# Statistics copies moved from VectorE to ScalarE, reflection in two strided copies, and a new table of steps

### Which function is being tuned?

```python
# x: (8, 32, 512, 512) f32; gn: 16 groups of 2 channels
x = x + blur5x5(gn(x), pad="reflect")        # separable Gaussian, per channel
q = round(clip(gn(x) * 128, -127, 127))      # input scale 2**-7
qw = round(clip(w / s_w, -127, 127))         # w: (32, 32, 3, 3), s_w a power of two
x = x + (-sum over (c, kh, kw) of |q_patch - qw[f, c, kh, kw]|) / 128   # pad 1, stride 1
```

### Which lines change?

ScalarE instead of VectorE copies the column sum (step 52) and x's mean (now step 60) out of `scal`; the mean has a semaphore of its own, `mean_copied`, and `copied1` now counts only the variance in the loop. The four reflected columns of each tile are written by two copies with a stride instead of four. x1's variance is copied at step 130, the centre made at 128, quantisation is at 138 and the clip at 142; the makers of some features and other steps are set anew. The numbers of D and A features in each half stay the same.

```diff
--- before.py
+++ after.py
@@ -40,14 +40,14 @@
 
 
 PREP_MAKERS = (
-    "DDADDDDADDDADDDDDDADDDDADADDADDDDDDA",
-    "DDADDADDDDDDDADADDDADDADDDDDDADDDDDA",
-    "DDDADDDADDADDDDDDADDDDDADADADDDDADDD",
-    "ADDDDADDDDDDDAADDDDDDDAADDDADDDDDDDA",
-    "DADDDADDDADDDDADDDDADADDDDADDDDADDDA",
+    "DDDADDDADDADDDDDDADDDDDAADDDADDDDDDA",
+    "DDADDADDDDDDDADDADDADDADDDDDDADDDDDD",
+    "AADDDDDDADADDDDDDADDADDDDADADDDDADDD",
+    "DDADDADDDDDDDAADDDDDDADADDDADDDDDDDA",
+    "DADDDADDDADDDADDDDDADADDDDADDDDDADDA",
     "DDDDDDADADDDDADDADDDDDDAADDDDDADDDDA",
-    "DDDDADDDADDDDADADDDDADDADDDDDADDDDAD",
-    "DADDDDDDADDDDDDADDADDDADDDDADADDDDAD",
+    "DDADDDDDDDAADDDADDDDDADADDDDDDDADDAD",
+    "DADDDDDDDDDADDDADDADDDADDDDADADDDDAD",
 )
 LATE_MAKERS = (
     "DDDADDDADDDDADDDADDDADDDDADDDADDDADD",
@@ -301,7 +301,7 @@
         x_loaded, x_early_loaded = sem("x_loaded"), [sem("x_early_%d_loaded" % b) for b in range(EARLY_HOMES)]
         reflected, halo_loaded = sem("reflected"), (sem("halo_first_loaded"), sem("halo_second_loaded"))
         wide_step, wide_ready = sem("wide_step"), sem("wide_ready")
-        cols_summed, cols_copied = sem("cols_summed"), sem("cols_copied")
+        cols_summed, cols_copied, mean_copied = sem("cols_summed"), sem("cols_copied"), sem("mean_copied")
         x_seen, x1_seen, act_step = sem("x_seen"), sem("x1_seen"), sem("act_step")
         sum1, sum2, copied1, copied2 = sem("sum1"), sem("sum2"), sem("copied1"), sem("copied2")
         spread1, spread2, coefs1_ready, coefs2_ready = sem("spread1"), sem("spread2"), sem("coefs1_ready"), sem("coefs2_ready")
@@ -328,22 +328,22 @@
 
         FINISH_AT = 0
         EVICT_AT = 8
-        S_STEPS = (112, 113, 115, 120, 121, 123, 131, 134, 139)
+        S_STEPS = (110, 112, 115, 120, 121, 123, 131, 134, 142)
         S_HI_STEP = 8
         S_TAKE_STEP = 7
-        S_LO_STEP = 13
+        S_LO_STEP = 11
         MEAN_STEPS = (52, 71, 113, 124)
-        COPY_STEPS = (56, 75, 122, 127)
-        CENTRE_STEP = 133
-        BLUR_STEPS = (1, 1, 4, 5, 6, 9, 15, 17, 20, 20, 25, 26, 27, 29, 32, 34, 42, 43, 44, 49, 49, 52, 53, 54, 59, 63, 64, 65, 65, 68,
-            68, 68, 69, 77, 79, 80, 81, 83, 84, 87, 89, 89, 91, 91, 98, 100, 101, 104)
-        X1_STEPS = (26, 50, 63, 85, 95, 111)
-        QUANTISE_STEP = 136
-        CLIP_STEP = 139
-        COL_STEPS = (12, 14, 14, 14, 14, 15, 16, 17, 18, 20, 21, 23, 27, 27, 28, 30, 33, 34, 34, 37, 38, 39, 41, 41, 42, 42, 42, 45, 46,
+        COPY_STEPS = (60, 75, 122, 130)
+        CENTRE_STEP = 128
+        BLUR_STEPS = (1, 1, 4, 4, 5, 9, 15, 17, 20, 20, 25, 26, 29, 29, 32, 34, 42, 43, 44, 49, 49, 52, 53, 55, 60, 64, 65, 66, 66, 68,
+            68, 68, 70, 79, 79, 80, 81, 83, 83, 87, 89, 89, 91, 91, 98, 99, 100, 104)
+        X1_STEPS = (24, 50, 63, 85, 95, 111)
+        QUANTISE_STEP = 138
+        CLIP_STEP = 142
+        COL_STEPS = (12, 14, 14, 14, 14, 15, 16, 17, 20, 20, 21, 23, 27, 27, 28, 30, 32, 33, 34, 37, 38, 39, 41, 41, 42, 42, 42, 45, 46,
             47, 47, 48)
         COLS_COPY_STEP = 52
-        REFLECT_STEP = 48
+        REFLECT_STEP = 47
         X_SQUARE_STEP = 68
         X1_SQUARE_STEP = 113
 
@@ -368,7 +368,7 @@
                     sync.dma_start(to[10 + 2 * s:12 + 2 * s, 0:3, :], rows_of[p][0:2, t + 1:t + 4, s:s + W]).then_inc(halo_loaded[ch], 16)
 
             def halo_first(g, p, blurred_before):
-                wait_counted(sync, reflected, 4 * g + 4)
+                wait_counted(sync, reflected, 2 * g + 2)
                 if blurred_before is not None:
                     wait_counted(sync, tile_blurred, blurred_before)
                 load_halo(p, 0, halo)
@@ -526,7 +526,8 @@
             coefs_x1 = [two(scale2, moment[:, 4:5], neg_half[:, :], ALU.pow), two(shift2, moment[:, 3:4], scale2, ALU.mult)]
 
             def loop_first_coefs(g, p, at):
-                wait_counted(pool, copied1, 2 * g + 2)
+                wait_counted(pool, mean_copied, g - AHEAD)
+                wait_counted(pool, copied1, g + (AHEAD + 2))
                 chain(at, coefs_x(p), coefs1_ready)
 
             def first_coefs(g, p, at):
@@ -580,8 +581,8 @@
                     act.wait_ge(x_early_loaded[p], 16 * (g // EARLY_HOMES) + 16)
                 else:
                     act.wait_ge(x_loaded, 16 * (g - AHEAD) + 16)
-                for dst, src in ((0, 4), (1, 3), (W + 2, W), (W + 3, W - 1)):
-                    nc.scalar.copy(rows_of[p][:, :, dst:dst + 1], rows_of[p][:, :, src:src + 1]).then_inc(reflected, 1)
+                nc.scalar.copy(rows_of[p][:, :, 0:W + 4:W + 3], rows_of[p][:, :, 4:W:W - 5]).then_inc(reflected, 1)
+                nc.scalar.copy(rows_of[p][:, :, 1:W + 3:W + 1], rows_of[p][:, :, 3:W + 1:W - 3]).then_inc(reflected, 1)
 
             def x_sum(g, p):
                 if g < AHEAD:
@@ -599,11 +600,21 @@
                 if isinstance(g, int):
                     act.wait_ge(act_step, 2 * g if g else 1)
                 else:
-                    act.wait_ge(copied1, 2 * g + 1)
+                    act.wait_ge(mean_copied, g - AHEAD)
                     act.wait_ge(q_stored, 32 * (g - 1))
                 mean = x_stats[:, 0:1] if isinstance(g, int) else moment[:, 0:1]
                 nc.scalar.activation(junk(g), rows_of[p][:, :, 2:2 + W], ACT.Square, bias=mean,
                                      accum_out=x_stats[:, 1:2]).then_inc(x_seen, 1)
+
+            def copy_cols(g):
+                act.wait_ge(cols_summed, g - AHEAD)
+                nc.scalar.mul(x_cols[:, :], scal[:, 4:5], -float(P) / GROUP_N).then_inc(cols_copied, 1)
+
+            def copy_mean(g):
+                act.wait_ge(sum1, 2 * g + 1)
+                act.wait_ge(coefs1_ready, g)
+                nc.scalar.mul(moment[:, 2:3], scal[:, 0:1], blur_sum)
+                nc.scalar.copy(moment[:, 0:1], scal[:, 0:1]).then_inc(mean_copied, 1)
 
             def x1_square(g, p):
                 act.wait_ge(x1_ready, 8 * g + 8)
@@ -670,6 +681,10 @@
                     x1_tiles(g, p, X1_STEPS.index(step))
                 if step == REFLECT_STEP:
                     reflect(g + 1, 1 - p)
+                if step == COLS_COPY_STEP:
+                    copy_cols(g + 1)
+                if step == COPY_STEPS[0]:
+                    copy_mean(g + 1)
                 if step == X_SQUARE_STEP:
                     x_square(g + 1, 1 - p)
                 if step == X1_SQUARE_STEP:
@@ -767,10 +782,6 @@
                                             pick.rearrange("p (a f) -> p a f", a=1).broadcast_to([P, 2 * UNITS, FU]), ALU.mult))
             chained(nc.vector.tensor_reduce(bias[:, :, :].rearrange("p a u -> p (a u)"), picked, AX, ALU.add))
 
-            def copy_cols(g):
-                dve.wait_ge(cols_summed, g - AHEAD)
-                nc.vector.tensor_scalar(x_cols[:, :], scal[:, 4:5], -float(P) / GROUP_N, None, ALU.mult).then_inc(cols_copied, 1)
-
             def copy_sum(g, n):
                 dve.wait_ge(sum1 if n < 2 else sum2, 2 * g + n % 2 + 1)
                 if n == 0:
@@ -809,7 +820,7 @@
                 def ordered():
                     dve.wait_ge(wide_step, wide_steps[0])
 
-                dve.wait_ge(reflected, 4 * g + 4)
+                dve.wait_ge(reflected, 2 * g + 2)
                 if g > 1:
                     dve.wait_ge(tile_blurred, 8 * (g - 2) + (ch + 1) * BANDS)
                 if wide_steps[0]:
@@ -853,9 +864,7 @@
             clip_q(AHEAD - 1)
 
             def prep_step(g, p, step):
-                if step == COLS_COPY_STEP:
-                    copy_cols(g + 1)
-                if step in COPY_STEPS:
+                if step in COPY_STEPS[1:]:
                     which = COPY_STEPS.index(step)
                     copy_sum(g + 1 if which < 2 else g, which)
                 if step == CENTRE_STEP:
@@ -925,7 +934,7 @@
                 if n % 2 == 0:
                     pe.wait_ge(seen, g + 1)
                     if n == 2:
-                        pe.wait_ge(copied1, 2 * g + 4)
+                        pe.wait_ge(copied1, 2 * g + 4 if isinstance(g, int) else g + (AHEAD + 3))
                     elif not (isinstance(g, int) and g < 2):
                         pe.wait_ge(copied2, 2 * g - 2)
                     nc.tensor.matmul(scal[:, n:n + 1], mean_m, stats[:, 0:1], start=True, stop=True).then_inc(summed, 1)
@@ -941,7 +950,7 @@
                 dst = blurred[:, (i + 2) % BLUR_BANKS, :]
                 if n == 0:
                     pe.wait_ge(centre_ready, g + 1)
-                    pe.wait_ge(reflected, 4 * g + 4)
+                    pe.wait_ge(reflected, 2 * g + 2)
                 if s == 0 and i >= BLUR_BANKS:
                     pe.wait_ge(x1_ready, 8 * g + (i - 2))
                 elif s == 0 and i < 2 and not (isinstance(g, int) and g == 0):
```

### What did one profiled run look like?

How to read it: one execution, slowest core, us unless ns; L and a number is a source line. 1 busy time by engine, 2 the same in 40 slices (tenths; PEclk the granted TensorE clock), 3 DMA queues, 4 the chain that set the end, 5 groups by cost and what they waited for, 6 DMA issues and landing times.

```text
span 33361.1 us, 759135 instructions
## 1 busy us (share of the span) xinstructions
PE 27508.8 (82%) x326544; PEld 10730.6 (32%) x327120; DVE 32863.2 (99%) x15415; ACT 32413.5 (97%) x7753; POOL 5057.3 (15%) x941
## 2 busy tenths in 40 slices
PE   8888888888888888888888888888888888766666
PEld 2333333333333333333333333333333333222222
DVE  5999999999999999999999999999999999999999
ACT  5999999999999999999999999999999999999999
POOL 2110201211012221012112001201011122100000
PEclk8999999999999999999999999999999999999999
DMA  4111111111111111111111111111111111110110
GB/s 135 40 46 47 41 43 47 43 43 40 50 43 41 43 47 43 44 41 50 44 41 43 48 42 44 41 49 43 41 46 47 41 43 43 40 25 21 24 25 18
DMA packets 706921, 1448.54 MB, mean 43 GB/s; under 512 B 152852, under 2 KB 284436, under 8 KB 695376
## 3 DMA queue, kind: packets, MB, share of 16 engines
q1 hardware_dynamic: 703568, 1398.62, 16.3%
HBM read 694.31 MB, written 672.14 MB: 41 GB/s over the span
## 4 chain that ended last, share of the span: by engine, by line
DVE 46%; issue 34%; POOL 10%; PE 7%; ACT 3%; DVEq 0%; DMA 0%; ACTq 0%; SPq 0%; POOLq 0%; PEld 0%; PEldq 0%
DVE feat_d L878 45%; POOL coef L512 9%; PE sums L1035 3%; ACT feat_a L692 3%; PE blurred L953 1%; PE sums L1046 1%; POOL spread L512 1%; PE sums L973 0%; PE sums L972 0%; DVE q_int L795 0%; DVEq L877 0%; PE sums L979 0%; PE blurred L979 0%; DVE centre L790 0%; PE blurred L973 0%
## 5 line engine op out<-in xcount | busy, mean ns | idle before, releaser
L878 DVE TENSOR_SCALAR feat_d<-xt,qw 128x8192 bf16 x14236 | 32313.3, 2349 | 30.2 <-PE sums L1035 28.2
L692 ACT ACTIVATE feat_a<-xt,neg_qw 128x8192 bf16 (+1 forms) x4196 | 29630.1, 7122 | 508.3 <-PE sums L1035 498.2
L1035 PE MATMUL sums<-feat_d,sel 128*32 128x512 bf16 x227776 | 15088.1, 395 | 3596.6 <-DVE feat_d L878 3559.1
L1035 PEld LDWEIGHTS sums<-feat_d,sel 128*32 128x32 bf16 x227776 | 5348.1, 99 | 12786.4 <-DVE feat_d L878 6924.2
L512 POOL TENSOR_TENSOR coef<-moment,neg_half 128x1 f32<-128x1 f32 x257 | 3946.2, 15355 | 17768.7 <-DVE moment L780 17300.6
L1035 PE MATMUL sums<-feat_a,sel 128*32 128x512 bf16 x67136 | 4672.6, 401 | 1608.3 <-ACT feat_a L692 1601.6
L953 PE MATMUL blurred<-xin,kept 128*128 128x512 f32 x7040 | 3896.7, 646 | 0.0
L1035 PEld LDWEIGHTS sums<-feat_a,sel 128*32 128x32 bf16 x67136 | 1607.2, 100 | 4311.2 <-ACT feat_a L692 2293.1
L953 PEld LDWEIGHTS blurred<-xin,kept 128*128 128x128 f32 x7040 | 1108.8, 191 | 1610.2 <-issue 1584.9
L908 PEld LDWEIGHTS scal<-kept,xin 128*128 128x128 f32 x7040 | 1039.1, 191 | 1132.2 <-issue 1132.2
L512 POOL TENSOR_TENSOR spread<-x_stats,moment 128x1 f32<-128x1 f32 x147 | 357.8, 2434 | 5939.2 <-DVE moment L782 5828.5
(11 more groups left out here) (120 smaller groups left out, 4350.3 us busy)
## 6 DMA issues: line engine op xcount, KB each, us to landing
res<-x_scratch SPq DMA_DIRECT2D x4096, 64.0 KB, 2.1
out<-res SPq DMA_DIRECT2D x4096, 64.0 KB, 1.9
xin<-x SPq DMA_DIRECT2D x122, 2048.0 KB, 9.3
x_scratch<-xin SPq DMA_DIRECT2D x120, 2048.0 KB, 7.6
xt<-q_scratch SPq DMA_DIRECT2D x256, 578.2 KB, 9.4
q_scratch<-q_int SPq DMA_DIRECT2D x256, 514.0 KB, 6.8
halo<-xin SPq DMA_DIRECT2D x2310, 12.0 KB
xt<-x SPq DMA_DIRECT2D x8, 2048.0 KB, 9.4
```

Of the source, the lines that this page charges most:

```text
L692: nc.scalar.activation(feature(feat_a, slot), taken(source, tap), ACT.Relu, bias=neg_qw[:, (u * FU + f) * TAPS + tap:(u * FU + f) * TAPS + ...
L878: nc.vector.tensor_scalar(feature(feat_d, slot), taken(source, tap), qw[:, (u * FU + f) * TAPS + tap:(u * FU + f) * TAPS + tap + 1], None, ...
L1035: ins = nc.tensor.matmul(sums[32 * j:32 * j + 32, u % 2, r * W:(r + 1) * W], sel[:, s * (FU + 1) + f, :], feat[:, slot, at:at + W], start= ...
```

### What were the times without the change?

| | before |
|---|---|
| median of 3 runs | 33,393.16 us |
| profiled execution: its time / its span | 33,362.9 / 33,361.1 us |
| TensorE busy | 27,508.8 us (82%) |
| VectorE busy | 32,863.2 us (99%) |
| ScalarE busy | 32,413.5 us (97%) |
| GpSimd busy | 5,057.3 us (15%) |
| granted TensorE clock, mean | 0.958 of full |
| 1,300 to 28,000 us: VectorE / ScalarE / TensorE busy | 26,573.0 / 26,155.9 / 22,681.6 us |

### Faster or slower?

Change in run time: +0.17%.

The changed kernel took 33,414.26 us against 33,351.21 us before, medians of 17 runs each; the ratio is 1.0017, with a 95% interval of 1.0011 to 1.0024. So it is slower by about 60 us, where 70 us less was forecast.

A forecast was written before the change was run, and what follows sets the result against it. VectorE was taken to bound the kernel where the change acts. The terms 23 + 55 - 10 + 3 came to about 70 us saved, so 33,320 us was predicted, range 33,210 to 33,440 us.

The forecast's parts named there:

- VectorE bounds the loop, and what ScalarE takes over fits into its waits: In the loop, 1,300 to 28,000 us: VectorE waits only 27.8 us before features, ScalarE 456.2 us before its own.
- Three copies less on VectorE, about 0.07 us each, 23 us: Three one-column copies per group leave VectorE, each delaying the next feature about 0.07 us; over 110 groups 23 us saved.
- the stated 2.27 us: VectorE's feature pace in the loop: 11,631 features in 26,408.2 us, one finished every 2.27 us.
- Two reflections fewer in the opening stage, about 3 us: ScalarE does two reflections fewer per group, in the opening stage too, worth about 3 us there.
- Half to three quarters of the 94.5 us before the variance copy are saved, and about 10 us are paid back elsewhere: Centre's wait comes first at step 128, variance copy at 130; about 55 us saved, about 10 us paid back.
- the one half that the forecast was read from: Before the change: GpSimd's power, started at 10069.23, ran 92.84 us until VectorE fell idle; queued operations then kept VectorE idle 2.55 us.
- It would be slower if GpSimd's powers were held up more often, or if the second one had too little time before quantisation: Slower case, chance 0.10: 2.5 us more in 50 groups would outweigh the copies, giving about 33,500 us.

### Why was the prediction wrong?

The measured change is +63 us (33,414 against 33,351 us, ratio 1.0017, 1.0011 to 1.0024), and 70 us less had been forecast. That 33,414 us lies within the stated range of 33,210 to 33,440 us is luck: the range reached past the time of the kernel before, and the change went the other way.

Here a *half* is the 144 steps in which one group is prepared; a half is *held up* when one of GpSimd's small operations for it, which else takes 2 to 4 us, runs for 7 to 95 us. These operations are a power for x's coefficients (the *first power*), two for x1's variance (the *spread*) and a power for x1's coefficients (the *second power*). Halves hold 111 or 112 features of VectorE, and are compared with wait-free ones of the same kind.

**The main cause** is the later place of two small pieces of VectorE's list, the centre at step 128 and the copy of x1's variance at 130 (it had been at 127). In a third to a half of the halves of these two kernels an operation of GpSimd is held up, mostly until VectorE next stops. Before the change VectorE first stopped at step 127; after it, at 128 or 130. TensorE meanwhile stands at step 124, where it needs GpSimd's result: at longest 5.3 us before, 8.9 us after. Both feature makers then run out of buffers. A half with the first power held up became longer than a wait-free one by 5.8 us instead of 2.7 us, on one chip; with the spread held up, by 6.8 instead of 1.7 us. With the centre and the variance copy put back to 133 and 127 and nothing else changed (the steps of the sum S, which TensorE makes in nine pieces and ScalarE copies out, were the old ones in both kernels of this comparison), the time fell from 33,647 to 33,467 us on one chip, from 1.0053 to 1.0006 of the kernel before. The kernel before with the four tail steps alone (centre, variance copy, quantisation, clip) took 33,735 against 33,447 us, 1.0092.

The parts do not simply add up, however. With these two steps alone put back in the changed kernel, so that the new steps of the sum S stayed, the price of a half held up by the first power or the spread fell to 3.0 or 3.6 us, but 68 halves were held up instead of the 36 and 43 of the changed kernel on other chips, and the kernel took 1.0023 of the one before, no less than the changed kernel's 1.0017 and 1.0025. Only with both groups of steps back was the loss gone. How the 63 us divide between the two groups is not known.

Point by point:

- *VectorE bounds the loop, and what ScalarE takes over fits into its waits.* Right. VectorE stayed 98 to 99% busy, and with the tail and S steps put back ScalarE's additional copies left no loss that could be measured.
- *Three copies less on VectorE, about 0.07 us each, 23 us.* Near enough. The halves in which VectorE waits for nothing went from 253.55 to 253.39 us (111 features) and from 255.82 to 255.63 us (112), so 0.16 to 0.19 us for the three, some 18 to 21 us in 110 halves. (The reading behind the 0.07 us needed a pace finer than the stated 2.27 us, by which the next feature comes no later at all: features started 2.262 to 2.273 us apart in that timeline, and 2.341 us apart across the copy.)
- *Two reflections fewer in the opening stage, about 3 us.* Not shown. The loop's first copy of x's variance came at 1,110.2 instead of 1,114.0 us in the first pair of profiles, but at 1,111.3 and 1,112.7 us in the second, and the loop's first feature 1.2 us earlier and 0.2 us later; over all profiles that copy came between 1,102 and 1,133 us.
- *Half to three quarters of the 94.5 us before the variance copy are saved, and about 10 us are paid back elsewhere.* **This is the step that failed.** The wait itself fell to 12.2 us, with 17.2 us of waiting at the centre, so that 65 us went, more than the 55 forecast. What was paid back was 138 us and not 10: VectorE's wait before its features went from 27.8 to 166.0 us. The forecast counted only VectorE's own idle time at the stop. It did not ask who else was standing for the same GpSimd result. In the one half that the forecast was read from, VectorE's wait of 2.55 us was the end of a chain in which TensorE had already stood 5.29 us; and a later stop for VectorE meant a longer one for TensorE, 7.09 us in the half shown after the change. The sum of VectorE's waits from 1,300 to 28,000 us rose by 74 us, the copies gave back some 18, and the difference, 56 us, is nearly all of the 60 us by which the 55 chunks became longer.
- *It would be slower if GpSimd's powers were held up more often, or if the second one had too little time before quantisation.* The right place, the wrong reason: held-up halves were fewer (36 instead of 49 in the first profiles, 43 instead of 57 on another chip), but each was dearer. The second power was held up as rarely as before (1 half of 108 in the first profiles, 3 on the other chip), at 10 to 11 us instead of 4.7 us, which is 6 and 16 us of the loss.
- *Not in the forecast at all: the steps of the sum S.* They act in the last nine chunks too, which prepare nothing, and made these 17 us longer (4,483.0 against 4,466.1 us); with the old S steps in the changed kernel they took 4,466.7 to 4,469.0 us. In the timeline ScalarE's second copy of S, at step 11 instead of 13, waited 1.13 us for TensorE, and VectorE's features waited 0.98 and 0.71 us at about that time. With the old S steps alone put back, however, the whole kernel was no faster (1.0053 of the kernel before, on a chip where 74 halves were held up).

What stays open: why the number of held-up halves differs so much, 36 to 81 of 108 over nine profiles and four chips; with it the kernel before's own median may move, which went from 33,351 to 33,458 us between chips, and most comparisons of parts here lie on different chips. Some first power operations end after 4.40 us, within two of VectorE's features, others start at the same distance from the copy before them (0.32 us) and run through forty. And in a pair of kernels in which waits of VectorE let every GpSimd operation through, the changed one was still 59 us slower, with 62 us more of waits for TensorE; about 14 us of that are the last nine chunks, and the rest was not taken apart (the steps of the sum S were the new ones in it, so they may be behind it; that was not tested).

### What carries over to other kernels?

A wait of the bounding engine may be the short end of a chain: before it is moved, look at what every other engine does in those microseconds, and price the wait by the length of the whole period, not by the idle time shown before one row. Moving a stop later on a saturated engine can lengthen the stand of an engine that feeds it, and the loss then comes back as many small waits on other lines. When steps are set anew together, take each group back alone and all together, on one chip: the groups may not add up, and most of these parts gained or cost less than the difference between chips. And when periods of two kinds take turns, compare each with its own kind, or the mix passes for a price.

### What did the runs show of the hardware?

GpSimd's power operation on 128 values took 0.55 us with VectorE idle, 4.40 us beside VectorE's bf16 features in most halves, and 84 to 95 us in others, through some 40 features in a row; with VectorE's stop moved to step 111 it took 64 us. Of 254 such powers of over 60 us in nine profiles, 251 ended as VectorE fell idle; three of 84 to 88 us and 27 of 25 to 32 us ended while it went on from one feature to the next. The Trainium skill, "SBUF — State Buffer", section "Who interferes with whom", says that a VectorE `tensor_scalar` in a two-port mode and a GpSimd instruction exclude each other for a whole instruction, by issue order. The traces agree that GpSimd waits for whole features: the first operation of the spread took 0.2 us with VectorE idle and else 2.1, 6.7 or 11.2 us before the change, some 4.5 us or two features of 2.27 us apart. That it can miss the gap between features some 40 times over was not to be expected from the rule.

Stands of TensorE of some microseconds were followed by the lower clock: after one of 7.09 us the granted clock was 0.50 (1.2 GHz), and the 16 products of a feature took 1.90 instead of 1.03 us, just when features had piled up; after one of 5.29 us it was 0.69 on average over 4 us.
